# Moving the transpose of the row maxima within a chunk of windowed attention

## The chip, the cores and the metric

The kernel runs on one core of one Trainium2 chip. The metric is the device time of one execution in microseconds (us). A core has five engines that run their own instruction streams and meet at semaphores: TensorE (PE) for matmuls and transposes, VectorE (DVE), ScalarE (ACT), GpSimd (POOL), and SyncE (SP), which here issues all the DMAs.

## The reference, cut to what matters

One transformer layer on 4096 tokens of width 256, all in float32, in which attention and the feed-forward part read the same normalised rows:

```
xn  = layernorm(x)
qkv = xn @ Wqkv.T + bqkv                 # 16 heads of 16
s   = q . k / sqrt(16), where j <= i and j >= i - 63, else -inf
att = softmax(s) @ v, then @ Wo.T + bo
ffn = (silu(xn @ wg.T) * (xn @ wu.T)) @ wd.T      # 768 hidden, integer weights / 127
out = x + att + ffn
```

## The kernel before

The 4096 tokens are cut into 16 chunks of 256, a chunk into two tiles of 128 tokens, and the 16 heads of a tile into four quarters. So a chunk has eight slots, k = 0 to 7: tile j = k // 4, quarter u = k % 4. All engines walk through the same slots, each with its own written order of work (the functions `step`); nothing reorders it at run time. Values in float32 are split in a high and a low part so that matmuls in shorter types keep the precision; "low part" below always means the difference between a value and its rounded high part.

In a slot PE does four things, in this order. It computes the scores by query for the quarter that lies five slots ahead (`scores_by_query`, L520), into one of two banks `ps_s`. It computes the scores by key of the present quarter (`scores_by_key`, L536 and L540), into `ps_t`; one of the accumulated matmuls there subtracts the row maxima, which come as rows of the tile `max_rows`. Then come fillers (`fillers`): gate and up matmuls, projections of later chunks, the output projection of the chunk before (`output`), transposes of x (L451) and y (L479). Last come the weighted sums over v of the slot before (`weighted_v`, L559 to L561), which wait for the high and the low part of its probabilities. Matmuls of float32 tiles all go through the helper `dense` at L415.

The row maxima of a tile take a path of their own over four engines. DVE reduces each quarter's scores by query to maxima (`maxima`, L938, four pairs of instructions per quarter, the second of each pair reading the accumulator). When the fourth quarter of a tile is done, POOL splits the maxima in three parts with four small instructions (`max_parts`, L1116 to L1122). PE transposes them (`transpose_max`, L528) into the second bank of `ps_s`, and ACT copies the result to `max_rows` (`max_out`, L800). PE waits for the copy ahead of the scores of the tile's first quarter, in slots 4 and 0. The fourth quarter of a chunk's second tile is reduced by DVE in slot 2; the first tile of the chunk to come has its fourth quarter in slot 6.

The probabilities also cross engines. ACT takes exponentials of the scores by key (L778) and rounds them to the high part `p_hi` (`p_high`, L784); the low part `p_lo` is a subtraction, on POOL for slots 0 and 7 and on DVE for the six others (`p_low`, L947). Only two buffers of each exist, so the exponentials of a slot wait for the low part of two slots before. The wait of `weighted_v` for the low part is the line

```
pe.wait_ge(*low_done(n))
```

The feed-forward part has a loop of its own between the engines: gate and up matmuls on PE, tanh on ACT (L790), the hidden product on DVE (L953 and L957), its high part on ACT (L795) and its low part on POOL (L1104). Some gate and up matmuls wait for an earlier hidden product, as it frees the bank they write.

Chunk 0 runs a variant with more matmuls and also squares the rest of the weights on ACT; the following chunks leave out products with weights whose low part is zero.

Of the kernel before, what the change touches and what calls it, by code (L numbers as in the profile page):

```python
# [42 lines left out]
TPC = CH // P  # L43
KT = D // P
HT = HID // P
NQ = 4
# [55 lines left out]
def layer_program(nc, x, Wqkv, bqkv, Wo, bo, w_gate, w_up, w_down,  # L102
# [7 lines left out]
    with ExitStack() as ctx:  # L110
# [165 lines left out]
        def wait(eng, s, count):  # L276

            if count > 0:
                eng.wait_ge(s, count)
# [6 lines left out]
        def is_last(c, n=1):  # L286
            return c >= NC - n

        def is_first(c):
            return c == 0  # L290
# [117 lines left out]
        def _(pe):  # L408
# [117 lines left out]
            def transpose_max(t):  # L526
                pe.wait_ge(s_nm, 4 * (t + 1))
                pe.transpose(max_cols_T, max_cols[:], identity_b[:]).then_inc(s_mT, 1)  # L528
# [35 lines left out]
            def fillers(c, b, k, exact):  # L564

                nb = 1 - b
                if k == 0:
                    pe.wait_ge(s_hf, HT * c + 2)
                    gate_up(c, b, 3, exact)
                    if not is_last(c):  # L570
                        pe.wait_ge(s_hf, HT * c + 3)
                        project_v(c + 1, nb)
                elif k == 1:
                    if not is_last(c):
                        pe.wait_ge(s_vf, c + 2)
                    else:
                        pe.wait_ge(s_hf, HT * c + 3)
                    gate_up(c, b, 4, exact)
                elif k == 2:
                    if not is_first(c):  # L580
                        pe.wait_ge(s_hf, HT * c + 4)
                        transpose_y(c - 1)
                    pe.wait_ge(s_hf, HT * c + 5)
                    gate_up(c, b, 5, exact)
                elif k == 3:
                    if not is_first(c):
                        pe.wait_ge(s_yhi, c)
                        pe.wait_ge(s_ylo, c)
                        pe.wait_ge(s_hhi, HT * c)
                        pe.wait_ge(s_hlo, HT * c)  # L590
                        output(c - 1, nb, 0, exact)
                    transpose_max(TPC * c + 1)
                    if not is_last(c, 2):
                        pe.wait_ge(s_hf, HT * c + 6)
                        transpose_x(c + 2)
                elif k == 4:
                    if not is_first(c):
                        output(c - 1, nb, 1, exact)
                    if not is_last(c, 2):
                        pe.wait_ge(s_xhi, c + 3)  # L600
                        pe.wait_ge(s_xlo, c + 3)
                        project(c + 2, b, 0, bank=ps_d[1])
                elif k == 5 and not is_last(c):
                    if not is_last(c, 2):
                        if is_first(c):
                            pe.wait_ge(s_hf, 4)
                        else:
                            pe.wait_ge(s_res, c)
                        project(c + 2, b, 1, bank=ps_d[0])
                        pe.wait_ge(s_qkf, 4 * c + 10)  # L610
                    else:
                        pe.wait_ge(s_hf, HT * c + 6)
                    gate_up(c + 1, nb, 0, exact)
                elif k == 6 and not is_last(c):
                    if not is_last(c, 2):
                        pe.wait_ge(s_qkf, 4 * c + 12)
                    else:
                        pe.wait_ge(s_res, c)
                    gate_up(c + 1, nb, 1, exact)
                elif k == 7 and not is_last(c):  # L620
                    pe.wait_ge(s_hf, HT * c + 7)
                    gate_up(c + 1, nb, 2, exact)
                    transpose_max(TPC * c + 2)
# [103 lines left out]
        def _(act):  # L727
# [45 lines left out]
            def exponentials(t, u):  # L773
                n = NQ * t + u
                act.wait_ge(s_t, n + 1)
                if n >= 2:
                    act.wait_ge(*low_done(n - 2))
                act.activation(p_f[:, u % 2], ps_t[u % 2][:], ACT.Exp).then_inc(s_exp, 1)  # L778

            def p_high(t, u):  # L780
                n = NQ * t + u
                act.wait_ge(s_exp, n + 1)
                wait(act, s_pv, n - 1)
                act.activation(p_hi[:, u % 2], p_f[:, u % 2], ACT.Copy).then_inc(s_phi, 1)  # L784
# [24 lines left out]
            def step(c, b):  # L809
                nb = 1 - b  # L810
                for k in range(TPC * NQ):
                    j, u = k // NQ, k % NQ
                    t = TPC * c + j

                    exponentials(t, u)
                    p_high(t, u)
                    if u == NQ - 1 and not (is_last(c) and j == 1):
                        max_out(t + 1, 1 - j)
                    if k < 4:
                        h_high(c, b, k + 2)  # L820
                    elif k >= 6 and not is_last(c):
                        h_high(c + 1, nb, k - 6)
                    if k == 2 and not is_first(c):
                        y_high(c - 1)
                    elif k in (4, 5) and not is_last(c, 2):
                        qk_out(c + 2, k - 4, bank=ps_d[5 - k])
                    if k < 3:
                        gate_tanh(c, k + 3)
                    elif k >= 5 and not is_last(c):
                        gate_tanh(c + 1, k - 5)  # L830
                    if is_first(c) and k < 3:
                        rest_of_weights(k)
                    if k == 1 and not is_last(c):
                        v_high(c + 1, nb)
                    elif k in (5, 6) and not is_last(c, 2):
                        qk_middle(c + 2, k - 5)
                    if k == 2 and not is_last(c, 2):
                        normalise(c + 2, b)
                    elif k == 3 and not is_last(c, 2):
                        x_high(c + 2, b)  # L840
# [44 lines left out]
        def _(dve):  # L885
# [89 lines left out]
            def step(c, b):  # L975
                nb = 1 - b
                for k in range(TPC * NQ):
                    j, u = k // NQ, k % NQ
                    t = TPC * c + j

                    if k > 0:
                        p_low(TPC * c + (k - 1) // NQ, (k - 1) % NQ)
                    elif not is_first(c):
                        p_low(t - 1, NQ - 1)
                    ahead = slot_ahead(c, b, k)
                    if ahead is not None:
                        maxima(ahead[0], ahead[1], ahead[3])
                    if k == 1 and not is_first(c):
                        normalise_y(c - 1, t - 1, 1, 1)
                    elif k in (3, 7):  # L990
                        normalise_y(c, t, j, 0)
                    elif k == 5:
                        normalise_y(c, t - 1, 0, 1)
                    if k == 0:
                        hidden(c, 3)
                        if not is_last(c):
                            v_out(c + 1)
                        if not is_last(c, 2):
                            moments(c + 2, b)
                    elif k == 1:  # L1000
                        if not is_last(c, 2):
                            dve.wait_ge(s_stats, c + 3)
                            mean_and_variance(c + 2)
                        hidden(c, 4)
                    elif k == 2:
                        if not is_first(c):
                            y_low(c - 1)
                        hidden(c, 5)
                    elif k == 3 and not is_last(c, 2):
                        x_low(c + 2, b)  # L1010
                    elif k == 4:
                        if not is_first(c):
                            residual(c - 1, nb)
                        if not is_last(c, 2):
                            halo(c + 2)
                        if is_first(c):
                            dve.wait_ge(s_restps, 1)
                            dve.tensor_copy(rest_total[:], ps_y[0][0:1, 0:1]).then_inc(s_rest, 1)
                    elif k >= 6 and not is_last(c):
                        if k == 6:  # L1020
                            hidden(c + 1, 0)
                        hidden(c + 1, k - 5)
# [180 lines left out]
```

## Time and profile before

| what | us |
|---|---|
| three executions | 485.56, 487.16, 487.73 |
| median | 487.16 |
| the profiled execution | 488.59 |
| its span, first to last instruction | 486.8 |
| busy in it: PE | 446.1 (92%) |
| DVE | 373.0 (77%) |
| ACT | 333.6 (69%) |
| POOL | 287.1 (59%) |

Every number from the trace is of the profiled execution, and its starts are counted from the start of the span. PE's matmuls are pipelined, and their ends are modelled: what one costs its neighbours is read from the distance between starts, not from its duration. In a row of a timeline the bracket at the end gives the idle time of the engine ahead of the instruction and what released it.

### The profile page before, as it was taken

Reading aid. Unit: us, or ns where it says so; the run is one execution under the profiler, and the core shown is the slowest. Engines: PE = TensorE matmul, PEld = TensorE weight load, DVE = VectorE, ACT = ScalarE, POOL = GpSimd, SP = SyncE. Lnnn points to the kernel's source line nnn. Section 1 sums busy time; section 2 is a strip of 40 time slices with the busy share of each in tenths; the row PEclk is TensorE's granted clock in tenths of the full one; section 3 lists DMA queues with packets and bytes.
Section 4 is the critical chain, followed back from the end, with each engine's and each line's share of the span. In section 5 each row is a group of like instructions: output and inputs, shape, how many; then the busy total and the mean of one; then the engine's idle time right before and its main releaser. Section 6 shows DMA issues by size and latency. Waiting matters only on the chain.

```text
span 486.8 us, 16876 instructions
## 1 busy us (share of the span) xinstructions
PE 446.1 (92%) x6271; PEld 412.9 (85%) x6271; DVE 373.0 (77%) x1664; ACT 333.6 (69%) x743; POOL 287.1 (59%) x435
## 2 busy tenths in 40 slices
PE   3678799999999999999999999999999999999855
PEld 2668698989899898989888998989898989988845
DVE  3366769788887979797887979697988879787840
ACT  4545967676878777676768777776767687765640
POOL 3525546676857757576758567575757586664410
PEclk9988979999999999999999999999999999999977
DMA  8835005242332325252413324252424233141000
GB/s 226 269 96 147 23 26 148 69 117 78 105 89 83 111 67 149 68 148 59 134 48 108 104 73 125 69 147 69 138 57 130 64 111 101 49 129 46 3 22 26
DMA packets 49331, 46.63 MB, mean 96 GB/s; under 512 B 4840, under 2 KB 48876, under 8 KB 49244
## 3 DMA queue, kind: packets, MB, share of 16 engines
q1 hardware_dynamic: 49248, 45.52, 33.1%
q8 instruction: 52, 0.85, 0.7%
q14 instruction: 31, 0.25, 0.2%
HBM read 8.54 MB, written 4.19 MB: 26 GB/s over the span
## 4 chain that ended last, share of the span: by engine, by line
PE 59%; DVE 19%; ACT 10%; issue 9%; DMA 1%; POOL 1%; SPq 0%; ACTq 0%; DVEq 0%; POOLq 0%
PE ps_d L415 39%; PE ps_s L520 5%; PE ps_t L536 4%; DVE raw_i L938 4%; PE ps_t L540 3%; DVE tanh_g L953 3%; DVE y L972 3%; DVE h_f L957 2%; ACT raw_i L778 2%; DVE stats L893 2%; DVE p_lo L947 2%; PE ps_y L559 2%; ACT tanh_g L790 2%; ACT qk_f L754 1%; PE ps_y L561 1%
## 5 line engine op out<-in xcount | busy, mean ns | idle before, releaser
L415 PE MATMUL ps_d<-xT_hi,w_hi 128*128 128x256 f32 x512 | 144.1, 304 | 8.8 <-ACT xT_hi L741 3.7
L938 DVE CUSTOM_DVE_ANT_0 raw_i<-ps_s,mask_rows 128x128 bf16<-128x128 f32 x512 | 117.1, 284 | 24.4 <-PE ps_s L520 24.3
L415 PE MATMUL ps_d<-xT_lo,w_hi 128*128 128x256 f32 x512 | 134.4, 287 | 0.0
L778 ACT ACTIVATE raw_i<-ps_t 128x512 f32<-128x512 f32 x128 | 76.9, 601 | 59.0 <-PE ps_t L540 58.9
L415 PEld LDWEIGHTS ps_d<-xT_hi,w_hi 128*128 128x128 f32 x512 | 99.6, 194 | 12.9 <-DVE h_f L957 7.1
L415 PEld LDWEIGHTS ps_d<-xT_lo,w_hi 128*128 128x128 f32 x512 | 99.8, 195 | 0.0
L784 ACT ACTIVATE p_hi<-raw_i 128x512 bf16<-128x512 f32 x128 | 80.8, 631 | 4.1
L1104 POOL TENSOR_TENSOR h_lo<-h_f,h_hi 128x256 fp32r<-128x256 f32 x96 | 76.6, 802 | 11.4 <-ACT h_hi L795 11.2
L947 DVE TENSOR_TENSOR p_lo<-raw_i,p_hi 128x512 bf16<-128x512 f32 x96 | 72.8, 759 | 6.9 <-ACT p_hi L784 6.7
L536 PE MATMUL ps_t<-max_rows,mask_sel 112*128 112x128 bf16 x512 | 75.5, 223 | 0.1
L540 PE MATMUL ps_t<-q_aug,k_aug 97*128 97x64 bf16 x1024 | 75.0, 193 | 0.0
L540 PEld LDWEIGHTS ps_t<-q_aug,k_aug 97*128 97x128 bf16 x1024 | 66.3, 99 | 0.0
L559 PE MATMUL ps_y<-v_win,p_hi 128*128 128x34 bf16 x512 | 53.3, 181 | 7.7 <-issue 6.3
L536 PEld LDWEIGHTS ps_t<-max_rows,mask_sel 112*128 112x128 bf16 x512 | 49.1, 96 | 11.6 <-issue 0.3
L520 PE MATMUL ps_s<-k_aug,q_aug 97*64 97x128 bf16 x1024 | 53.2, 226 | 4.6 <-DVE w_lo L1027 1.7
L953 DVE SCALAR_TENSOR_TENSOR tanh_g<-tanh_g,ps_d 128x256 f32<-128x256 f32 x96 | 40.2, 419 | 19.5 <-ACT tanh_g L790 17.7
L1099 POOL TENSOR_TENSOR x_bo<-x_in,bo_rows 128x512 f32<-128x512 f32 x16 | 27.6, 1726 | 45.1 <-DVE out_rows L929 45.1
L559 PEld LDWEIGHTS ps_y<-v_win,p_hi 128*128 128x128 bf16 x512 | 41.4, 96 | 14.6 <-issue 9.6
L561 PE MATMUL ps_y<-v_win,p_lo 128*128 128x34 bf16 x512 | 52.0, 178 | 0.0
L560 PE MATMUL ps_y<-v_win,p_hi 128*128 128x34 bf16 x512 | 52.0, 178 | 0.0
L415 PE MATMUL ps_d<-xT_hi,w_lo 128*128 128x256 f32 x164 | 49.2, 300 | 0.0
L415 PE MATMUL ps_d<-w_hi,h_hi 128*128 128x256 f32 x192 | 47.6, 284 | 0.0
(115 smaller groups left out, 1139.3 us busy)
## 6 DMA issues: line engine op xcount, KB each, us to landing
k_aug<-k_parts SPq DMA_DIRECT2D x96, 160.0 KB, 2.8
q_aug<-q_parts SPq DMA_DIRECT2D x96, 128.0 KB, 2.5
x_in<-in_L_attn_x SPq DMA_DIRECT2D x16, 256.0 KB, 2.7
out_rows_dram<-out_rows SPq DMA_DIRECT2D x16, 256.0 KB, 2.1
v_win<-v_win SPq DMA_DIRECT2D x16, 136.0 KB, 2.5
v_win<-v_win SPq DMA_DIRECT2D x32, 68.0 KB, 2.1
raw_qkv<-in_L_attn_Wqkv SPq DMA_DIRECT2D x1, 768.0 KB, 5.7
raw_i<-in_L_ffn_w_gate SPq DMA_DIRECT2D x1, 768.0 KB, 10.3
```

The lines of the kernel that those rows point to most:

```text
L415: mm = pe.matmul(dst, a, m, start=first and n == 0, stop=last and n == len(pairs) - 1, skip_group_check=True)
L520: mm = pe.matmul(ps_s[u % 2][half * W:(half + 1) * W, i * P:(i + 1) * P], q_aug[b][0:ROWS, g // 2, g % 2, tok:tok + W], k_aug[b][0:ROWS, g ...
L536: pe.matmul(ps_t[u % 2][:, i * P:(i + 1) * P], mask_sel[:, g], max_rows[:, j], start=True, stop=False, skip_group_check=True)
L540: mm = pe.matmul(ps_t[u % 2][:, i * P + half * W:i * P + (half + 1) * W], k_aug[b][0:ROWS, g // 2, g % 2, tok:tok + P], q_aug[b][0:ROWS, g ...
L559: pe.matmul(o, hi, v_hi, start=True, stop=False, skip_group_check=True)
L561: mm = pe.matmul(o, lo, v_hi, start=False, stop=True, skip_group_check=True)
L778: act.activation(p_f[:, u % 2], ps_t[u % 2][:], ACT.Exp).then_inc(s_exp, 1)
L784: act.activation(p_hi[:, u % 2], p_f[:, u % 2], ACT.Copy).then_inc(s_phi, 1)
L938: ins = dve.tensor_tensor_reduce(masked[:, u % 2, i], ps_s[u % 2][:, i * P:(i + 1) * P], mask_rows[:], -1.0, -2.0 * NEG, ALU.add, ALU.min, ...
L947: dve.tensor_tensor(p_lo[:, u % 2], p_f[:, u % 2], p_hi[:, u % 2], ALU.subtract).then_inc(s_plo, 1)
L953: dve.scalar_tensor_tensor(tanh_g[:, m % 2], tanh_g[:, m % 2], 1.0, src[:, 0:CH], ALU.add, ALU.mult).then_inc(s_gt, 1)
L1104: pool.tensor_tensor(h_lo[:, b, m], h_f[:, m % 3], h_hi[:, b, m].bitcast(F32), ALU.subtract).then_inc(s_hlo, 1)
```

## The change

Three orders are changed, and no instruction is added or removed. On PE, the transpose of the maxima of a chunk's second tile goes from behind the output projection in slot 3 to the front of that slot's fillers, behind the scores by key. On ACT, the copy of that transpose goes from behind `p_high` to ahead of it, in slot 3 alone; the copy in slot 7 stays behind. On DVE, the maxima of slot 2 (the fourth quarter of that tile) go ahead of the low part of the probabilities of slot 1, which DVE takes in the same slot.

```
@@ fillers (PE) @@
                 elif k == 3:
+                    transpose_max(TPC * c + 1)
                     if not is_first(c):
...
                         output(c - 1, nb, 0, exact)
-                    transpose_max(TPC * c + 1)
                     if not is_last(c, 2):
@@ step (ACT) @@
                     exponentials(t, u)
+                    if k == 3:
+                        max_out(t + 1, 1 - j)
                     p_high(t, u)
-                    if u == NQ - 1 and not (is_last(c) and j == 1):
+                    if k == 7 and not is_last(c):
                         max_out(t + 1, 1 - j)
@@ step (DVE) @@
+                    ahead = slot_ahead(c, b, k)
+                    if ahead is not None and k == 2:
+                        maxima(ahead[0], ahead[1], ahead[3])
                     if k > 0:
                         p_low(TPC * c + (k - 1) // NQ, (k - 1) % NQ)
                     elif not is_first(c):
                         p_low(t - 1, NQ - 1)
-                    ahead = slot_ahead(c, b, k)
-                    if ahead is not None:
+                    if ahead is not None and k != 2:
                         maxima(ahead[0], ahead[1], ahead[3])
```

## Rows read from the trace of the kernel before

**Rows 1.** The page, busy us (share of the span) and instructions: PE.
```profile
PE 446.1 (92%) x6271; PEld 412.9 (85%) x6271; DVE 373.0 (77%) x1664; ACT 333.6 (69%) x743; POOL 287.1 (59%) x435
```

**Rows 2.** Windows, one chunk: stretch, us, busy us of PE, PEld, DVE, ACT, POOL, clock, DMA.
```profile
298.22:325.01 26.79, 26.28 (x392) 24.39 (x388) 22.44 (x104) 19.85 (x46) 17.74 (x27) 1.00 0.33 96
```

**Rows 3.** The chain that ended last, around two chunk boundaries: start, us, what.
```profile
299.09 1.21 PE ps_d L415 x8
...
315.58 0.37 ACT tanh_g L790
...
316.77 0.69 DVE p_lo L947
```

**Rows 4.** Timeline of PE, slot 2 and the start of slot 3, chunk 9.
```profile
298.22 0.63 PE L479 MATMUL ps_d<-identity,y 128*128 128x128 f32 x4
299.09 0.38 PE L415 MATMUL ps_d<-xT_hi,w_hi 128*128 128x256 f32 x1 [0.24 <-DVE h_f L957]
...
300.15 0.19 PE L559 MATMUL ps_y<-v_win,p_hi 128*128 128x34 bf16 x1
...
300.54 0.41 PE L520 MATMUL ps_s<-k_aug,q_aug 97*64 97x128 bf16 x8
...
301.37 0.37 PE L415 MATMUL ps_d<-w_hi,yT_hi 128*128 128x256 f32 x1
```

**Rows 5.** Timeline of DVE, the same stretch.
```profile
298.62 0.42 DVE L957 SCALAR_TENSOR_TENSOR h_f<-tanh_g,ps_d 128x256 f32<-128x256 f32 x1
298.95 0.69 DVE L947 TENSOR_TENSOR p_lo<-raw_i,p_hi 128x512 bf16<-128x512 f32 x1
299.56 0.28 DVE L938 CUSTOM_DVE_ANT_0 raw_i<-ps_s,mask_rows 128x128 bf16<-128x128 f32 x1
...
300.40 0.08 DVE L938 DVE_READ_ACCUMULATOR2_ANT neg_max<- 128x1 f32 x1
300.50 0.69 DVE L922 TENSOR_TENSOR yT_lo<-ps_d,yT_hi 128x512 fp32r<-128x512 f32 x1
```

**Rows 6.** Timeline of PE, slot 3 of chunk 7 and of chunk 15.
```profile
246.92 0.41 PE L520 MATMUL ps_s<-k_aug,q_aug 97*64 97x128 bf16 x8 [0.41 <-issue]
...
458.78 0.36 PE L415 MATMUL ps_d<-w_hi,yT_hi 128*128 128x256 f32 x1 [0.71 <-issue]
```

**Rows 7.** Timeline of DVE, slot 1 of chunk 9, the end of its maxima.
```profile
297.02 0.08 DVE L938 DVE_READ_ACCUMULATOR2_ANT neg_max<- 128x1 f32 x1
297.02 0.20 DVE L966 RECIPROCAL recip<-ps_y 128x8 f32<-128x8 f32 x1
```

**Rows 8.** Timeline of PE, slot 7 of chunk 9, the weighted sums of slot 6.
```profile
317.56 0.18 PE L559 MATMUL ps_y<-v_win,p_hi 128*128 128x34 bf16 x1 [0.23 <-issue]
```

**Rows 9.** Timeline of PE, slot 3 of chunk 0.
```profile
58.96 0.63 PE L451 MATMUL ps_d<-identity,xn 128*128 128x128 f32 x4 [2.34 <-ACT xn L735]
```

**Rows 10.** Timeline of PE, the transpose of the maxima in the prologue and in chunk 9.
```profile
44.21 0.26 PE L528 MATMUL ps_s<-identity_b,max_cols 128*112 128x128 bf16 x1
44.29 0.37 PE L415 MATMUL ps_d<-xT_hi,w_hi 128*128 128x256 f32 x1
...
303.58 0.22 PE L528 MATMUL ps_s<-identity_b,max_cols 128*112 128x128 bf16 x1
303.64 0.60 PE L451 MATMUL ps_d<-identity,xn 128*128 128x128 f32 x4
```

**Rows 11.** Timeline of POOL, slots 2 and 3 of chunk 9.
```profile
300.56 0.22 POOL L1116 TENSOR_TENSOR max_cols<-neg_max,one 128x16 bf16<-128x16 f32 x1 [0.87 <-DVE neg_max L938]
...
301.46 0.22 POOL L1122 TENSOR_TENSOR max_cols<-neg_max_rest,max_cols 128x16 bf16<-128x16 f32 x1
301.63 0.74 POOL L1104 TENSOR_TENSOR h_lo<-h_f,h_hi 128x256 fp32r<-128x256 f32 x1
```

**Rows 12.** Waits of ACT: engine, line, waited for, us in total, times, longest.
```profile
ACT max_rows L800 <- PE ps_s L528: 17.8, 17, 2.1
```

**Rows 13.** Timeline of DVE, slot 3 of chunk 9.
```profile
301.89 1.03 DVE L947 TENSOR_TENSOR p_lo<-raw_i,p_hi 128x512 bf16<-128x512 f32 x1
```

More of the change, by code:

```diff
@@ L585, in fillers @@
                 elif k == 3:
+                    transpose_max(TPC * c + 1)
                     if not is_first(c):
@@ L591, in fillers @@
                         output(c - 1, nb, 0, exact)
-                    transpose_max(TPC * c + 1)
                     if not is_last(c, 2):
@@ L815, in step @@
                     exponentials(t, u)
+                    if k == 3:
+                        max_out(t + 1, 1 - j)
                     p_high(t, u)
-                    if u == NQ - 1 and not (is_last(c) and j == 1):
+                    if k == 7 and not is_last(c):
                         max_out(t + 1, 1 - j)
@@ L979, in step @@
                     t = TPC * c + j
+                    ahead = slot_ahead(c, b, k)
+                    if ahead is not None and k == 2:
+                        maxima(ahead[0], ahead[1], ahead[3])
                     if k > 0:
@@ L984, in step @@
                         p_low(t - 1, NQ - 1)
-                    ahead = slot_ahead(c, b, k)
-                    if ahead is not None:
+                    if ahead is not None and k != 2:
                         maxima(ahead[0], ahead[1], ahead[3])
```

## The prediction

> **What bounds the kernel now.** Read first the busy line and the windows by chunk: TensorE (PE) is busy 92% of the span [rows 1], and a chunk in the middle takes 26.79 us, of which PE's records cover 26.28 at full granted clock [rows 2]. So nearly every gap of PE is lost time, and the question for an edit is whether it opens or closes one. Read next the chain of waits over one chunk. It is a ring: late in a chunk ScalarE's (ACT) tanh releases VectorE (DVE), the low part of the probabilities of slot 6 follows it, DVE runs from there to the hidden product of slot 1, and that releases PE's gate-and-up matmuls of slot 2; from there PE leads on [rows 3]. The reader is to see that the ring crosses from DVE to PE in slot 2, at 299.09, just where the change reorders DVE.
>
> Third, the timeline of PE in slot 2. The transposes of y start at 298.22, the gate-and-up matmuls only at 299.09 (idle before them, put down to DVE's h_f), the weighted sums of slot 1 (PV) at 300.15, the next scores by query at 300.54, the output projection at 301.37 [rows 4]. Fourth, DVE beside it: the hidden product is done at 298.62 + 0.42 = 299.04, the low part of slot 1 runs from 298.95 to 299.64, the maxima from 299.56 to 300.48, y's low part from 300.50 [rows 5]. PV needs that low part, and has it 0.51 us (300.15 - 299.64) before it wants it.
>
> Chunks 1 to 14 show this order, ten of them (2 to 5, 8 to 13) with these distances within 0.03 us. Chunks 1, 6, 7 and 14 differ in one thing: the scores by query of slot 3 come 0.2 to 0.4 us later after PV, as in the row at 246.92, whose releaser is only "issue" [rows 6].
>
> **Part 1: DVE's maxima ahead of the low part, slot 2.** No instruction is added. DVE takes the maxima at 298.95. Four maxima last 0.84 us from the start of the first (299.56) to the last read of the accumulator (300.40) [rows 5]; elsewhere the next instruction starts together with that read (both at 297.02) [rows 7]. The low part then runs 298.95 + 0.84 = 299.79 to 300.48 (0.69 us). From the end of a low part to a PV that waits for it: slot 6's is done at 316.77 + 0.69 = 317.46 [rows 3] and PV starts at 317.56 [rows 8], so 0.10. PV of slot 1 starts at 300.58 in place of 300.15: **0.43 us lost per chunk**. The cover of 0.51 is gone, and everything queued on PE behind this wait (scores of slot 3, output projection, all later slots) moves with it. If the next instruction waits until the maxima are written, as the start of y's low part at 300.50 allows (0.94 in place of 0.84), it is 0.53. I take 0.43, since the pair at 297.02 shows the same succession.
>
> Behind the low part on DVE stands y's low part: 300.40 at the earliest after the change, 300.50 before; it is off the path, since output projection moves 0.43 later. ACT's exponentials of slot 3 also wait for this low part; done at 300.48, it is over 1 us ahead of the scores they read (ready after 301.37 even now).
>
> Count: ten regular chunks x 0.43 = 4.3 us. In the four others the late scores may swallow the shift (0) or move with it (0.43); nothing in the trace decides, I take half: 4 x 0.215 = 0.9. Chunk 0 counts nothing: its slot 3 waits 2.34 us for ACT's normalised rows ahead of the transposes of x [rows 9]. Nor chunk 15, whose output projection already waits 0.71 us [rows 6]. Sum **5.2 us**, bounds 4.3 and 14 x 0.53 = 7.4.
>
> **Part 2: the transpose of the maxima (TM) moved on PE.** One matmul in either place. At its old place it costs 303.64 - 303.58 = 0.06 us, leaning on the transposes of x; between scores and a gate-and-up matmul it cost 44.29 - 44.21 = 0.08 in the prologue [rows 10]. So +0.02 x 16 = **0.3 us**; bounds: nothing, and 16 x (0.26 - 0.06) = 3.2 if none of its 0.26 record were covered by neighbours. Its wait moves ahead of the output projection, so that 18 matmuls would now queue behind a late POOL. POOL's four splits of the maxima run from 300.56, 0.08 after the maxima, to 301.46 + 0.22 = 301.68 [rows 11]. After the change the maxima end at 298.95 + 0.92 = 299.87, so POOL needs 299.95 to 301.07; TM comes at 301.37 + 0.43 = 301.80. No stall.
>
> **Part 3: ACT's copy of the maxima ahead of p_high, slot 3.** The copy comes to rest behind exponentials that end after TM, so ACT loses its wait for the transpose (17.8 us over 17 waits in all [rows 12]) and p_high of slot 3 comes later by that one copy. Neither stands in the ring: scores by query follow PV without a gap, and p_high is wanted a slot later. Nothing, either way. SP's queue is not passed; POOL's order is unchanged.
>
> **A rule weighed.** A low part ran 1.03 us in place of 0.69 when it started at 301.89 [rows 13], while POOL's h_lo held from 301.63 to 302.37 [rows 11]. The Trainium skill (SBUF — State Buffer, Who interferes with whom) says that a DVE instruction with two SBUF inputs and a GpSimd one that reads SBUF exclude each other, the one that starts first keeping the shared pair for its whole length; the trace agrees in this one place. By it the moved low part (from 299.79) starts ahead of POOL's splits (299.95), so POOL would be the one to wait, until 300.48: the splits would end at 300.48 + 1.12 = 301.60, still before TM at 301.80, and the sum stays.
>
> **Sum.** 5.2 + 0.3 = 5.5 us. The profiled execution took 488.59 us (span 486.8), so it would take 494.1; it lies 1.43 above the median of 487.16, and on the median the forecast is **492.6**.
>
> **Rivals.**
> A. Given back. PE waits twice more per chunk: some of 298.22 to 299.09 for the hidden product, and 0.23 in slot 7 [rows 4, 8]. If what leads DVE to those points were not PE's own earlier work, PE would arrive later at waits that end at the same time and lose nothing of part 1; 0.3 of part 2 would stay, 487.5. For it: the two waits together exceed 0.43. Against: the ring shows ACT's tanh ahead of DVE's run, and that tanh reads the gate matmul of slot 6, which PE issues after all it lost. Chance 0.11.
> B. Collision on DVE. If the low part now meets POOL's splits as the one at 301.89 met h_lo, it takes 1.03: another 0.34 x 14 = 4.8 us, 497.4 on the median. For it: both are released within 0.2 us of each other. Against: DVE would start first. Chance 0.08.
> C. Faster. The mechanism: ACT's wait for TM in slot 3 (17.8 / 17 = 1.05 us), not PE, paces the second half of a chunk, since h_hi, the copy of x's transposes and the exponentials stand behind it. If it decided, up to 1.05 x 15 = 15.7 would come back, less 5.5: 487.16 - 10.2 = 477.0. It decides only from the point where PE waits for one of ACT's results in slots 3 or 4. Against: PE shows no wait there in the regular chunks, and nothing of ACT's copy stands in the ring. Chance 0.05.
> The forecast itself has 0.76, with its own range from 4.3 (491.4) to 7.4 + 3.2 = 10.6 (497.8).
>
> **How the numbers follow.** What a measurement of this kernel can tell from no change is about 0.5%, here 2.4 us: 484.7 to 489.6. Slower beyond that: forecast 0.76 and B 0.08, 0.84. Within: A, 0.11. Faster: C, 0.05. The range from 489.3 to 496.8 leaves out most of A, of B and all of C, and the tip in which TM is wholly uncovered.
>
> **What would show it.** Right: in slot 2 of the regular chunks PV starts some 1.5 us after the gate-and-up matmuls (before 1.06), waiting for DVE's p_lo; a chunk of about 27.2 us; ACT's wait for TM gone; TM ahead of the output projection without idle time before it; the wait of 0.23 in slot 7 still there. Wrong: if PV's distance stays 1.06, part 1 fails; if it grows and the chunk stays 26.8, A holds; if the low part in slot 2 takes 1.03, B; if chunks are shorter than 26.8, C.

## The result, and the profile after

| | median us (lowest to highest, runs) |
|---|---|
| before | 487.75 (485.22 to 491.45, 17) |
| changed | 492.12 (489.47 to 494.89, 17) |

The ratio is 1.0087 with a 95% interval of 1.0063 to 1.0111: slower by 4.4 us, where 5.5 were forecast, and clear of no change. The profiled execution of the changed kernel took 494.89 us (span 493.1), the longest of its 17. Its chunk 5 takes 30.23 us, 3.0 more than a regular one: the last copy of k for the next chunk landed 4.7 us after its issue, so PE stood idle 1.40 us ahead of the scores of slot 3; and from 195.86 to 199.27 the granted clock of PE was 0.50 (1.2 GHz in place of 2.4), so that the output projection took 199.56 - 195.81 = 3.75 us, where a regular chunk has 308.45 - 306.25 = 2.20.

```profile
194.93 0.41 PE L520 MATMUL ps_s<-k_aug,q_aug 97*64 97x128 bf16 x8 [1.40 <-issue]
...
195.81 0.53 PE L415 MATMUL ps_d<-w_hi,yT_hi 128*128 128x256 f32 x1
...
199.56 0.60 PE L451 MATMUL ps_d<-identity,xn 128*128 128x128 f32 x4
...
195.86:199.27 3.41, 3.41 (x20) 3.41 (x18) 1.15 (x9) 1.59 (x4) 1.72 (x3) 0.50 0.35 81
```

(The last row is of the windows.) No other profile here shows a granted clock under 1.00 in chunks 1 to 13, so this chunk is left aside.

A regular chunk, in the windows (columns as in [rows 2]): 27.23 us in place of 26.79, with the same instructions on PE: 0.44 us per chunk are lost. (PE's records cover 0.15 more than before, 26.43 in place of 26.28: the matmul ahead of the new idle time shows its whole modelled length there, and the idle time itself 0.29.)

```profile
302.62:329.85 27.23, 26.43 (x392) 24.41 (x388) 22.24 (x104) 19.84 (x46) 18.05 (x27) 1.00 0.32 89
```

PE's timeline of that chunk, slots 2, 3 and 7, answers to [rows 4], [rows 8] and [rows 10].

```profile
302.62 0.63 PE L479 MATMUL ps_d<-identity,y 128*128 128x128 f32 x4
303.49 0.39 PE L415 MATMUL ps_d<-xT_hi,w_hi 128*128 128x256 f32 x1 [0.24 <-DVE h_f L959]
...
304.98 0.18 PE L559 MATMUL ps_y<-v_win,p_hi 128*128 128x34 bf16 x1 [0.29 <-issue]
...
305.37 0.41 PE L520 MATMUL ps_s<-k_aug,q_aug 97*64 97x128 bf16 x8
...
306.14 0.22 PE L540 MATMUL ps_t<-q_aug,k_aug 97*128 97x64 bf16 x2
306.20 0.24 PE L528 MATMUL ps_s<-identity_b,max_cols 128*112 128x128 bf16 x1
306.25 0.37 PE L415 MATMUL ps_d<-w_hi,yT_hi 128*128 128x256 f32 x1
...
308.45 0.60 PE L451 MATMUL ps_d<-identity,xn 128*128 128x128 f32 x4
...
322.38 0.18 PE L559 MATMUL ps_y<-v_win,p_hi 128*128 128x34 bf16 x1 [0.23 <-issue]
```

The gate-and-up matmuls still start 0.87 us after the transposes of y. The weighted sums follow them after 304.98 - 303.49 = 1.49 us; it was 300.15 - 299.09 = 1.06. There is the idle time, and it carries "issue" although it is a wait: these sums wait for two semaphores, and DVE's own timeline shows what came last. Here it is (answering to [rows 5]), and POOL's (to [rows 11]).

```profile
303.01 0.42 DVE L959 SCALAR_TENSOR_TENSOR h_f<-tanh_g,ps_d 128x256 f32<-128x256 f32 x1
303.35 0.28 DVE L940 CUSTOM_DVE_ANT_0 raw_i<-ps_s,mask_rows 128x128 bf16<-128x128 f32 x1
...
304.19 0.08 DVE L940 DVE_READ_ACCUMULATOR2_ANT neg_max<- 128x1 f32 x1
304.19 0.69 DVE L949 TENSOR_TENSOR p_lo<-raw_i,p_hi 128x512 bf16<-128x512 f32 x1
...
304.36 0.60 POOL L1120 TENSOR_TENSOR max_cols<-neg_max,one 128x16 bf16<-128x16 f32 x1 [0.36 <-DVE neg_max L940]
...
304.90 0.69 DVE L924 TENSOR_TENSOR yT_lo<-ps_d,yT_hi 128x512 fp32r<-128x512 f32 x1
...
305.64 0.22 POOL L1126 TENSOR_TENSOR max_cols<-neg_max_rest,max_cols 128x16 bf16<-128x16 f32 x1
```

The low part starts together with the last read of the accumulator, ends at 304.88, and the sums start 0.10 later. POOL's first split took 0.60 us here against 0.22 [rows 11], and ended 0.08 after the low part. The splits ended at 305.86, and the transpose at 306.20 did not wait. ACT's wait for that transpose all but went, and turned up at the next thing ACT needs from PE:

```profile
ACT xT_hi L741 <- PE ps_d L451: 15.7, 13, 2.6
...
ACT max_rows L800 <- PE ps_s L528: 2.1, 2, 1.8
```

It was 17.8 us over 17 waits [rows 12]; none of it came back as time.

### The profile page after: what moved, and what is told of

It reads as the page before. It is cut to its first block, busy times and chain, and to the rows that moved or that the text cites. A ratio compares the mean times of both kernels' runs of the same rounds, so it can differ in the third digit from the quotient of the medians.

```text
span 493.1 us, 16876 instructions
## 1 busy us (share of the span) xinstructions
PE 447.0 (91%) x6271; PEld 411.8 (84%) x6271; DVE 369.9 (75%) x1664; ACT 332.8 (67%) x743; POOL 292.7 (59%) x435
## 4 chain that ended last, share of the span: by engine, by line
PE 64%; DVE 16%; issue 8%; ACT 7%; DMA 2%; SPq 1%; ACTq 0%; DVEq 0%
PE ps_d L415 41%; PE ps_s L520 5%; PE ps_t L536 5%; PE ps_t L540 4%; DVE raw_i L940 4%; DVE tanh_g L955 2%; PE ps_y L559 2%; DMA raw_i<-in_L_ffn_w_up 2%; DVE y L974 2%; DVE stats L895 2%; DVE h_f L959 2%; ACT raw_i L778 2%; PE ps_y L560 2%; PE ps_y L561 2%; PE ps_d L451 1%
## 5 line engine op out<-in xcount | busy, mean ns | idle before, releaser
L415 PEld LDWEIGHTS ps_d<-xT_lo,w_hi 128*128 128x128 f32 x512 | 98.8, 193 | 0.0
L949 DVE TENSOR_TENSOR p_lo<-raw_i,p_hi 128x512 bf16<-128x512 f32 x96 | 69.3, 722 | 6.9 <-ACT p_hi L784 6.8
L415 PE MATMUL ps_d<-w_hi,h_lo 128*128 128x256 f32 x192 | 48.3, 287 | 0.0
```

What stands on the lines that cost most here:

```text
L415: mm = pe.matmul(dst, a, m, start=first and n == 0, stop=last and n == len(pairs) - 1, skip_group_check=True)
L949: dve.tensor_tensor(p_lo[:, u % 2], p_f[:, u % 2], p_hi[:, u % 2], ALU.subtract).then_inc(s_plo, 1)
```

## The experiments

All medians below stand against runs of the kernel before on the same chip; ratios are to it. A ratio is the record's own estimate from all these runs and not the quotient of the two medians (491.67 / 486.80 would be 1.0100); what an edit does to a chunk is read from the trace.

**DVE's order alone.** The third hunk of the change (DVE), without the other two.

> Only the order on DVE is changed (maxima of slot 2 ahead of the low part of slot 1); PE and ACT stay as in the kernel before. Theory (the low part of slot 1 is needed by PE's weighted sums and comes 0.43 us late): the weighted sums start 1.49 us after the gate-and-up matmuls of slot 2 in place of 1.05, a regular chunk takes 27.2 us in place of 26.8, and the time is that of the changed kernel, about 4 to 6 us (0.9 to 1.2%) above the kernel before. Rival (the moved transpose or the copy ahead of p_high carry the loss): a chunk of 26.8 and less than 1 us.

Measured: 491.67 against 486.80 us, ratio 1.0083 (1.0055 to 1.0112). PE's timeline, slots 2 and 3:

```profile
301.13 0.38 PE L415 MATMUL ps_d<-xT_hi,w_hi 128*128 128x256 f32 x1 [0.24 <-DVE h_f L957]
...
302.63 0.18 PE L559 MATMUL ps_y<-v_win,p_hi 128*128 128x34 bf16 x1 [0.28 <-issue]
```

1.50 us, and chunks of 27.23 to 27.26 from 2 to 13. This hunk carries the whole loss of the full change.

**PE's and ACT's order alone.** The first two hunks (PE and ACT), without the third.

> Only PE and ACT are changed (transpose of the maxima directly behind the scores by key, copy ahead of p_high); DVE keeps the low part first. Theory: in the kernel before POOL's splits end 3.46 us after the transposes of y, and the scores by key of slot 3 end at 3.15; the transpose would have to wait to about 3.55, so PE stands 0.3 to 0.4 us ahead of the output projection in the ten regular chunks, 3 to 5 us (0.6 to 1.0%) in all, from another wait than in the full change. Rival (the moved transpose is free, and only the order on DVE costs): no wait, chunk 26.8, within 1 us of the kernel before.

Measured: 492.84 against 486.80 us, ratio 1.0099 (1.0067 to 1.0132). PE's timeline, slot 3 of chunk 9, and POOL's last split:

```profile
303.16 0.22 POOL L1124 TENSOR_TENSOR max_cols<-neg_max_rest,max_cols 128x16 bf16<-128x16 f32 x1
...
303.43 0.26 PE L528 MATMUL ps_s<-identity_b,max_cols 128*112 128x128 bf16 x1 [0.20 <-POOL max_cols L1124]
303.64 0.35 PE L415 MATMUL ps_d<-w_hi,yT_hi 128*128 128x256 f32 x1
```

The transpose waits for POOL and starts 3.51 us after the transposes of y, where the output projection started at 3.15 [rows 4]; the projection then starts 0.21 after it, not 0.05. Chunks 2 to 13 take 27.23 to 27.38 us. So each half of the change costs about as much alone as the whole: the transpose can go early without a wait only if the maxima come early, and making them come early costs 0.43.

**The sums behind the scores.** In the changed kernel, PE takes the late sums after the scores of slot 3.

```
                     scores_by_key(t, j, b, u)
+                    if k == 3:
+                        weighted_v(TPC * c, 0, b, 1)
...
-                    if k > 0:
+                    if k > 0 and k != 2:
```

> The changed kernel, with PE's weighted sums of slot 1 taken behind the scores by query and by key of slot 3 (0.83 us of work that does not need the low part). Theory: the low part is then there in time and the wait of 0.43 goes; but the transpose of the maxima, behind these sums, comes at 3.16 us after the transposes of y while POOL's splits end at 3.24, so 0.1 to 0.25 of it comes back as a wait for POOL; a regular chunk takes 26.9 to 27.05 us, and the time is 2.5 to 4.5 us under the changed kernel. Rival (the late low part holds up something else than these sums, such as ACT's exponentials of slot 3): chunk stays at 27.2.

Measured: 491.68 against 486.80 us, ratio 1.0110 (1.0067 to 1.0154), and with that no gain on the changed kernel that the runs can show: the expected time was missed. Windows of chunk 9:

```profile
297.97:325.03 27.06, 26.54 (x391) 24.45 (x388) 22.21 (x104) 19.74 (x46) 18.03 (x27) 1.00 0.33 95
```

PE's timeline in slot 3 of chunks 9 and 14:

```profile
300.81 0.18 PE L559 MATMUL ps_y<-v_win,p_hi 128*128 128x34 bf16 x1
...
301.26 0.26 PE L528 MATMUL ps_s<-identity_b,max_cols 128*112 128x128 bf16 x1
301.47 0.35 PE L415 MATMUL ps_d<-w_hi,yT_hi 128*128 128x256 f32 x1
...
435.86 0.41 PE L520 MATMUL ps_s<-k_aug,q_aug 97*64 97x128 bf16 x8 [0.64 <-DMA q_aug<-q_parts]
```

The wait for the low part is gone, and the chunk is 27.06 us, just above the expected 27.05 (the transpose now waits for POOL). But PE reaches the scores of slot 3 earlier and waits more often for q and k of the next chunk: it stands idle 0.12 to 0.64 us ahead of them in six of the chunks 1 to 14, where the kernel before has four. The profiled execution, the fastest of its six runs, took 489.23 us, the median 2.4 more; how much of the miss is such waiting is open. What the lateness of the copies costs is taken up below.

**The same swap where it is covered.** The kernel before, with `k == 2` in the third hunk made `k == 5`.

> The kernel before, with the same swap on DVE (maxima ahead of the low part) made in slot 5 in place of slot 2. There PE reaches the weighted sums that need the low part some 1.3 us after the low part would be done even in the swapped order. Theory (the swap costs only where its cover is thinner than the 0.84 us of the maxima): no wait, chunk 26.8, within 1 us of the kernel before. Rival (the order itself costs, in any slot, as DVE idles longer for the scores): 0.2 to 0.4 us per chunk, 3 to 6 us.

Measured: 488.54 against 486.80 us, ratio 1.0022 (1.0000 to 1.0045). Windows of chunk 9:

```profile
298.99:325.80 26.81, 26.29 (x391) 24.40 (x388) 22.57 (x104) 19.84 (x46) 17.64 (x27) 1.00 0.36 103
```

DVE's and PE's timeline in its slot 5:

```profile
310.55 0.29 DVE L938 CUSTOM_DVE_ANT_0 raw_i<-ps_s,mask_rows 128x128 bf16<-128x128 f32 x1 [1.23 <-PE ps_s L520]
...
311.40 0.69 DVE L947 TENSOR_TENSOR p_lo<-raw_i,p_hi 128x512 bf16<-128x512 f32 x1
...
313.37 0.19 PE L559 MATMUL ps_y<-v_win,p_hi 128*128 128x34 bf16 x1
```

The low part ends at 312.09, 1.28 us before PE wants it, and the regular chunks have their 26.79 to 26.81. In the regular chunks the order costs nothing where there is cover, and the rival's 3 to 6 us are excluded. The median is 1.7 us up, outside the expected 1 us, in the profile by late scores in eight chunks; whether the swap brings these more often is open.

**Fewer copies of q and k**, in the kernel before and in the changed one: from chunk 2 on, one q and one k copy less.

```
-                        if q_part == part:
+                        if q_part == part and (c < 2 or slot < 5):
...
```

> The kernel before, from chunk 2 on without the copies of the sixth of the six products of q and k (a q and a k copy less per chunk; the scores then use an older chunk's rows for that product). Theory (the late scores by query of slot 3 in some chunks wait for the last of these copies, which land some 2.05 us after their issue ends): the last copy is issued 0.6 us or more earlier, chunks whose scores were late for that reason have them at 2.32 us, and only those late for another reason stay; 0 to 1.5 us faster than the kernel before. Rival (none of the late scores comes from the copies): same.

> The changed kernel with the same copies left out from chunk 2 on. Theory: in the changed kernel the scores come 0.43 later and seldom meet a late copy, so it gains next to nothing from fewer copies, and stands against the kernel before with fewer copies at 0.43 in nearly every chunk: 5.5 to 6.5 us slower than that one. Rival (the 0.43 is partly lost for another reason than late copies): the distance stays at 4 to 5 us.

Measured: 486.32 us before, ratio 0.9973 (0.9956 to 0.9990); 491.96 us changed, ratio 1.0089 (1.0066 to 1.0112); both on one chip against 487.51. With fewer copies no chunk of the kernel before from 2 to 13 has late scores (all at 2.32 or 2.33 us after the transposes of y, all chunks 26.78 to 26.82 us), in the changed one all stand at 2.74 or 2.75. Windows of chunk 10, first of the one, then of the other kernel:

```profile
323.15:349.93 26.78, 26.27 (x391) 24.38 (x388) 22.43 (x104) 19.84 (x46) 17.73 (x27) 1.00 0.30 83
```

```profile
328.41:355.63 27.22, 26.42 (x391) 24.38 (x388) 22.24 (x104) 19.85 (x46) 18.09 (x27) 1.00 0.31 86
```

The late scores by query of [rows 6] come from these copies. They cost the kernel before 1.2 us (0.5 to 2.1 by the interval), and the changed kernel, whose scores come 0.43 later in any case, next to nothing. The trace shows the wait itself: in every chunk of every profile here in which PE stands idle ahead of these scores, they start 0.09 us after the last copy of k issued ahead of them has landed. In chunk 7 of the kernel before, that copy took 4.3 us from issue to landing (the median of all is 2.8), and the scores followed at 246.92 with 0.41 us idle; in the changed kernel they start no later after the transposes of y, 2.75 us in place of 2.79, and without idle time. First SP's row and the time to landing before, then PE before and PE changed:

```profile
242.50 0.60 SPq L362 DMA_DIRECT2D k_aug<-k_parts  x1
...
DMA to landing us min/median/max: 4.3/4.3/4.3
...
244.13 0.63 PE L479 MATMUL ps_d<-identity,y 128*128 128x128 f32 x4
...
248.18 0.63 PE L479 MATMUL ps_d<-identity,y 128*128 128x128 f32 x4
...
250.93 0.41 PE L520 MATMUL ps_s<-k_aug,q_aug 97*64 97x128 bf16 x8
```

The distance between the two without them is 5.64 us, 14 x 0.43 = 6.0 nearly undiminished.

**The rule turned round.** If work on DVE or PE ahead of a point where the other waits is the cost, taking work away from there should gain. Four versions of the kernel before.

First, the scores by key of slot 3 moved into PE's idle time in slot 2:

```
+                    scores_by_key(TPC * c, 0, b, 3)
                     pe.wait_ge(s_hf, HT * c + 5)
                     gate_up(c, b, 5, exact)
...
-                    scores_by_key(t, j, b, u)
+                    if k != 3:
+                        scores_by_key(t, j, b, u)
```

> The kernel before, with the scores by key of slot 3 (0.48 us of PE work that waits for nothing late) taken in slot 2 between the transposes of y and the gate-and-up matmuls, where PE stands idle for DVE's hidden product. Theory (DVE's run sets the start of these matmuls, so PE work put ahead of them is free): the matmuls start 0.05 to 0.15 us later than now, the scores by query of slot 3 likewise, and slot 3 lacks 0.48 of work; but the output projection needs the low part of y, ready at about 3.0 us after the transposes of y (it starts at 3.15 now), and the scores by query wait for q and k of the next chunk to land, so only 0.1 us per chunk come back: 1 to 2 us faster, or nothing. Rival (the idle time is no true slack): slower by up to 0.48 a chunk, 6 us.

Measured: 484.34 against 487.52 us, ratio 0.9944 (0.9917 to 0.9971); more than expected. Windows of chunk 10:

```profile
322.68:349.31 26.63, 26.06 (x391) 24.35 (x388) 22.46 (x104) 19.89 (x46) 17.77 (x27) 1.00 0.33 93
```

PE's timeline, the start of its output projection, and DVE's, the low part of y:

```profile
325.75 0.36 PE L415 MATMUL ps_d<-w_hi,yT_hi 128*128 128x256 f32 x1 [0.29 <-issue]
...
324.96 0.69 DVE L924 TENSOR_TENSOR yT_lo<-ps_d,yT_hi 128x512 fp32r<-128x512 f32 x1
```

Of the 0.48 us moved, 0.17 per chunk come back. The gate-and-up matmuls start 0.94 us after the transposes of y in place of 0.87, and the output projection has new idle time of 0.29: as expected it waits for y's low part, which ends at 325.65, 0.10 before it. The copies' lateness falls into this idle time, so the late scores cost nothing more (chunks 2 to 13 take 26.63 to 26.65 us, those with late scores too); this the expectation had not counted.

Second, the low part of slot 6 ahead of the last hidden product of that slot:

```
                         if k == 6:
                             hidden(c + 1, 0)
+                            p_low(t, u)
                         hidden(c + 1, k - 5)
...
-                    if k > 0:
+                    if k > 0 and k != 7:
```

> The kernel before, with the low part of slot 6 taken on DVE in slot 6, ahead of the last hidden product, where DVE stands idle 0.80 us for ACT's tanh; now it runs behind that product and PE waits 0.23 to 0.38 us for it in slot 7. It is the rule of the changed kernel turned round: a low part moved to where DVE has time. Theory: that product starts 0.1 later, the wait in slot 7 goes, DVE's run from there to the product that releases slot 2 starts some 0.4 earlier, and a chunk takes 26.4 to 26.5 us in place of 26.8: 4 to 6 us (0.8 to 1.2%) faster. Rival (the wait only moves to the next place where PE meets DVE, slot 2): chunk 26.8, within 1 us.

Measured: 486.75 against 487.52 us, ratio 0.9984 (0.9959 to 1.0009). Windows of chunk 10:

```profile
323.98:350.80 26.82, 26.13 (x391) 24.35 (x388) 22.69 (x105) 20.09 (x46) 17.78 (x26) 1.00 0.33 91
```

The timeline of PE in its slot 2, then of DVE and POOL around the early low part:

```profile
325.07 0.39 PE L415 MATMUL ps_d<-xT_hi,w_hi 128*128 128x256 f32 x1 [0.46 <-DVE h_f L957]
...
341.37 1.00 DVE L947 TENSOR_TENSOR p_lo<-raw_i,p_hi 128x512 bf16<-128x512 f32 x1 [0.22 <-ACT p_hi L784]
...
340.66 1.16 POOL L1092 TENSOR_TENSOR q_parts<-qk_f,q_parts 128x512 bf16<-128x512 f32 x1
341.78 0.68 POOL L1119 TENSOR_TENSOR max_cols<-neg_max,one 128x16 bf16<-128x16 f32 x1
```

The rival was right: the wait in slot 7 went, and the one in slot 2 rose from 0.24 to 0.46; the chunk stays at 26.82. The moved low part also met POOL's work, which held until 341.82, and took 1.00 in place of 0.69; POOL's next instruction, started behind it, took 0.68.

Third, both together, and fourth, the second with mean and variance behind the hidden product that releases slot 2:

```
+                        hidden(c, 4)
                         if not is_last(c, 2):
                             dve.wait_ge(s_stats, c + 3)
                             mean_and_variance(c + 2)
-                        hidden(c, 4)
```

> Both of the two edits before: scores by key of slot 3 into slot 2, low part of slot 6 ahead of the last hidden product. Theory: the gains add, as they lie at two places of the ring, 5 to 7 us faster; if the output projection's wait for y's low part takes the first gain back, the time is that of the second edit alone.

> The early low part of slot 6, and the two small instructions of the layer norm's mean and variance (0.25 us) taken on DVE behind the hidden product that releases PE's slot 2 in place of ahead of it. Theory: what stands on DVE ahead of that product stands in the ring, so 0.1 us per chunk more than with the early low part alone (the product would then wait for tanh), 1 to 1.5 us. Rival: POOL's scale and shift come later by 0.7 and the row normalisation on ACT with them; if that reaches the transposes of x in slot 3, nothing or a loss.

Measured: the third 483.94 us, ratio 0.9926 (0.9900 to 0.9952), 3.6 us faster where 5 to 7 were expected: its regular chunks take 26.54 to 26.63 us, and PE stands idle 0.19 to 0.24 us in them ahead of the output projection. The fourth 484.26 us, ratio 0.9944 (0.9920 to 0.9968), 2.5 us under the early low part alone where 1 to 1.5 were expected: its regular chunk is 26.55 us, against 26.82, for 0.25 us of DVE work moved.

**All three**: the edits of the third and fourth version in one kernel.

> The kernel before with three edits together: scores by key of slot 3 in slot 2 ahead of the gate-and-up matmuls, the low part of slot 6 ahead of the last hidden product, mean and variance behind the hidden product that releases slot 2. Theory (each takes PE or DVE work out of the place where one waits for the other): the matmuls of slot 2 are then bound by PE's own work (0.94 us after the transposes of y), the wait in slot 7 stays small, and a regular chunk takes 26.35 to 26.5 us; 5 to 7 us faster than the kernel before. Rival: the output projection's wait for y's low part, or q and k of the next chunk landing late, hold slot 3, and the time is that of the best pair, 3 to 4 us faster.

Measured: 481.28 (479.66 to 483.30) against 487.51 us, ratio 0.9873 (0.9845 to 0.9901). It is faster than both kernels. Windows of chunk 11:

```profile
347.49:374.01 26.52, 26.01 (x392) 24.40 (x388) 22.25 (x104) 20.14 (x46) 18.02 (x26) 1.00 0.37 104
```

A regular chunk takes 26.43 to 26.54 us, a little above the expected 26.35 to 26.5; the time is as the theory had it. Mean and variance moved alone was not run.

## Why the prediction was right

**Part 1, the low part of slot 1: right, in place and size.** 0.43 us per chunk were forecast, and 1.49 - 1.06 = 0.43 measured. The start of the low part at the accumulator's last read, its 0.69 and the 0.10 to the sums all came as forecast, and the DVE order alone brings the loss of the full change (1.0083 and 1.0087).

**The four other chunks: right in kind, the share guessed too small.** The forecast let the late scores swallow half of the shift there and counted the other half, 0.9 us. They swallowed nearly all: the scores of slot 3 start 2.74, 2.72, 2.79 and 2.58 us after the transposes of y in chunks 1, 6, 7 and 14 of the kernel before, and 2.97, 2.75, 2.75 and 2.62 in the changed one, 0.3 us later in all four together. So part 1 came to 4.3 + 0.3 = 4.6 where the forecast had 5.2; the runs with fewer copies, by which the lateness costs 1.2 us, say 6.0 - 1.2 = 4.8. The cause, which the prediction left open, is the landing of the copies.

**Part 2, the transpose moved: right, and smaller still.** It cost 306.25 - 306.20 = 0.05 in the new place and 0.06 in the old [rows 10]; 0.3 us had been put down for it. It did not wait: 3.58 us after the transposes of y, as forecast, with POOL done at 3.24 (3.38 by the rule weighed).

**Part 3, the copy on ACT: right.** ACT's wait for the transpose went, as forecast; it turned up at the copy of x's transposes (15.7 us), and no time came of it.

**The rule weighed: the trace agrees in the order, not in the length.** The low part started first and kept its 0.69; POOL's first split, 0.17 later, took 0.60 in place of 0.22. The Trainium skill (SBUF — State Buffer, Who interferes with whom) says that the second to start is blocked; both the order and who pays came out so. The length did not: blocked until the low part's end, the split would have ended 0.22 after it, and it ended 0.08 after.

**The rivals.** A (given back) fell: the wait in slot 7 is still 0.23 and that of slot 2 still 0.24. B (collision on DVE) fell, as DVE started first; it did happen in the version with the early low part of slot 6. C fell: with ACT's wait down from 17.8 to 2.1 us the change costs as much as DVE's order alone, where that wait is still 17.3.

**The sum.** 4.6 and nothing for part 2 are 4.6 us, against 4.4 measured (3.1 to 5.4 by the interval); the forecast's 5.5 is too high by the swallowed share and by the 0.3 of part 2.

## What to carry to other kernels

Ahead of a reorder on an engine that is not the bottleneck, look at who waits for the instruction that goes back, and subtract: here the cover was 0.51 us, of which 0.10 pass between the end on DVE and the start on PE, so 0.41 count. Against 0.84 us put in front, PE paid the difference of 0.43 in every regular chunk, while the same swap in a slot with over 1 us of cover left the regular chunk as it was. A wait that looks large on an engine (ACT's 17.8 us) is worth nothing unless the chain of waits runs through it. And the idle time of the bottleneck names its own cure: work of its own that waits for nothing late, put ahead of the wait, and foreign work taken from ahead of the instruction that ends it, gave 1.3% together, where the first alone gave 0.6% and the early low part alone nothing that the runs can show.

## What the runs showed of the hardware that was not expected

Behind a transpose of the maxima that waited for POOL, the output projection started 0.21 us later; behind one that did not, 0.05 (both between bf16 scores and float32 matmuls). It is not the transpose that holds it: in chunks 2 and 7 of the version with the sums behind the scores the transpose started without idle time at 3.43 and 3.39 us after the transposes of y, and the projection still at 3.50, as where the transpose had waited and started at 3.29. So the projection follows POOL's last split: it starts 0.26 us after its end there and in the version with PE's and ACT's order alone. The four semaphore waits that the code has between transpose and projection may take the time, which no run shows.

And the copies of q and k from SBUF to SBUF set a floor for the scores that need them. Where these were late, they started 2.0 us or more after the end of the last copy's issue, in the chunk below 382.31 - (379.68 + 0.61) = 2.02, and always 0.09 after its landing, though PE's row mostly has "issue" and not the DMA as releaser. The rows are of SP's queue, with the time to landing, and PE in slot 3 of chunk 12, in the version with the swap in slot 5.

```profile
379.68 0.61 SPq L362 DMA_DIRECT2D k_aug<-k_parts  x1
...
DMA to landing us min/median/max: 2.5/2.5/2.5
...
382.31 0.41 PE L520 MATMUL ps_s<-k_aug,q_aug 97*64 97x128 bf16 x8 [0.52 <-issue]
```

Chunks 6 and 7 had late scores in several kernels although their last copy was issued over 3 us earlier. There the copy itself took longer, 4.3 us from issue to landing in both chunks of the kernel before; with fewer copies these are not late either. Why a copy takes 2.5 us in one chunk and 4.3 in another is open.

Last, the granted clock: in chunk 5 of the changed kernel's profile it fell to 0.50 for 3.4 us, 0.9 us after PE had gone on from an idle time of 1.40 us. That cost 3.75 - 2.20 = 1.55 us, about as much again as the late copy; whether the one brought the other no run shows.
